# An edge list sorted and scattered in three parts instead of one, and row degrees counted by TensorE instead of VectorE

## The diff under test

The edges come in as 125 partitions of 1650 columns. They are now taken in three parts by columns: columns 0 to 1023, 1024 to 1535 and 1536 to 1649. Each part is sorted by itself, in a network of 128 x 1024, 128 x 512 and 128 x 128; the part of 512 goes first, then that of 128, then that of 1024. The first part is scattered plainly, the others with an indirect DMA that adds to what is in A. The parts take 500, 112 and 1000 indirect DMAs. GpSimd starts a part when its list is there and all DMAs of the part before have landed. Progress is told by the last part alone, 8 DMAs to a turn, and up to three turns are under way. The sorts of the parts follow each other on VectorE without a pause, and layer norm and mixing come behind all three.

In layer 0 `count` is gone from VectorE. TensorE multiplies a 128 x 128 block of fp16 ones with each of the 49 column tiles of A in a half group and adds up in one PSUM bank, ahead of the sums with the same tiles.

```diff
-F = 2048
-F_ACT = 3 * F // 4
-BITS, ROW_BITS = 18, 11
+PART_BITS = 7
+PARTS = [(512, 1024, 512, 0), (128, 1536, EC - 1536, 512), (1024, 0, 1024, 640)]
+WMAX = max(w for w, _, _, _ in PARTS)
+ROWS_OF = [-(-EP * n // w) for w, _, n, _ in PARTS]
+TURNS = ROWS_OF[-1]
...
+            def scatter(i, q, arrived):
+                w, _, _, at = PARTS[i]
+                for m in range(w // P):
+                    col = at + m * P + q
+                    nc.gpsimd.indirect_dma_start(A, bass.IndirectOffsetOnAxis(ap=addr[:, col:col + 1], axis=0),
+                                                 cnt16[:, col:col + 1], None,
+                                                 compute_op=ALU.bypass if i == 0 else ALU.add).then_inc(scat[arrived], 16)
+                    sent[arrived] += 16
+
+            for i, (w, _, _, _) in enumerate(PARTS):
+                pool.wait_ge(lists_ready, 2 * i + 2)
+                for s in range(3):
+                    ge(pool, scat[s], sent[s])
+                last = i == len(PARTS) - 1
+                per = 1 if last else 2 * WMAX // w
+                for turn in range(-(-ROWS_OF[i] // per)):
+                    s = turn % 3
+                    if turn >= 3:
+                        pool.wait_ge(scat[s], sent[s])
+                        if last:
+                            pool.sem_inc(landed, 1)
+                    for q in range(turn * per, min((turn + 1) * per, ROWS_OF[i])):
+                        scatter(i, q, s)
...
+            def sort_part(i):
+                w, lo, n, at = PARTS[i]
+                rb = row_bits(w)
...
+                for k in range(1, rb + PART_BITS + 1):
+                    if k > rb:
+                        for half in (0, 1):
+                            turned_over(keys[1 - a[0]])
...
+                    for b in range(min(k, rb) - 1, -1, -1):
+                        exchange(1 << b)
...
+            for i in range(len(PARTS)):
+                sort_part(i)
...
-                        for u in range(TG):
-                            dve.wait_ge(a_in[u], along(lambda g_: 16 * PASSES[l, g_, b][3][u] + 16, g, lo))
-                            of_u = inv[:, cols] if u == 0 else mean[:, u % 2, :]
-                            nc.vector.reduce_sum(of_u, a_ring[:, u, :, :].rearrange("p c r -> p r c"), AX).then_inc(a_counted, 1)
...
                         pe.wait_ge(a_in[u], along(lambda g_: 16 * PASSES[l, g_, b][3][u] + 16, g, lo))
+                        if l == 0:
+                            for cc in range(TG):
+                                last = nc.tensor.matmul(ps_cnt[b][:, 0:HR], ones16[:], a_ring[:, u, cc, :],
+                                                        start=(u == 0 and cc == 0), stop=(u == TG - 1 and cc == TG - 1))
+                            if u == TG - 1:
+                                last.then_inc(cnt_done, 1)
...
-                        pe.wait_ge(cnt_ready, 2 * g + b + 1)
-                        nc.tensor.matmul(ps_cnt[b][:, 0:HR], ones_f[:], inv[:, b * HR:(b + 1) * HR],
-                                         start=True, stop=True).then_inc(cnt_done, 1)
```

More of the change, by code:

```diff
@@ L30, with row_bits, act_share, first_home @@
 KEY_PAD = 0x44000000
-EW_BITS = 7
-EW = -(-EC // (1 << EW_BITS)) << EW_BITS
-SPARE = 7168
[L34 to L38, removed]
+PARTS = [(512, 1024, 512, 0), (128, 1536, EC - 1536, 512), (1024, 0, 1024, 640)]
+WMAX = max(w for w, _, _, _ in PARTS)
+LISTS = sum(w for w, _, _, _ in PARTS)
+ROWS_OF = [-(-EP * n // w) for w, _, n, _ in PARTS]
+LAST_W = PARTS[-1][0]
+TURNS = ROWS_OF[-1]
+SPARE = 7168
+A_ROWS = SPARE + (P * WMAX >> CB)
+def row_bits(w):
+    return w.bit_length() - 1
+def act_share(w):
+    return 3 * w // 4 if w >= 4 * P else 0
+def first_home(w):
+    bits = row_bits(w) + PART_BITS
+    return (bits * (bits + 1) // 2 + 2 * PART_BITS) % 2
+def home_at_turns(w):
+    rb, a = row_bits(w), first_home(w)
+    a = (a + rb * (rb + 1) // 2) % 2
+    homes = []
+    for k in range(rb + 1, rb + PART_BITS + 1):
+        for stages in (k - rb, rb):
+            homes.append(a)
+            a = (a + 1 + stages) % 2
+    assert a == 0
+    return homes
+TURN_OVERS = 2 * PART_BITS + 2
 EARLY = [(3, 0), (3, 1), (4, 0), (4, 1), (5, 0), (5, 1), (6, 0)]
@@ L86, in passes @@
     order += [(1, g, b, range(known(g, b), TG)) for g in range(TG) for b in range(2)]
-    table, n, last, loads, counted = {}, 0, [0] * TG, [0] * TG, [0] * TG
+    table, n, last, loads = {}, 0, [0] * TG, [0] * TG
     for l, g, b, us in order:
-        table[l, g, b] = (us, n, list(last), list(loads), list(counted))
+        table[l, g, b] = (us, n, list(last), list(loads))
         for u in us:
-            if l == 0:
-                counted[u] = TG * (2 * g + b) + u + 1
             n += 1
@@ L154, in build @@
         a_ring = arena[:, ZW:].bitcast(f16).rearrange("p (u c r) -> p u c r", u=TG, c=TG)
-        addr = sb("addr", [P, F], i32)
-        cnt16 = sb("cnt16", [P, F], f16)
+        addr = sb("addr", [P, LISTS], i32)
+        cnt16 = sb("cnt16", [P, LISTS], f16)
         gws = sb("gws", [P, 2, 4, EXPERTS * D], f16)
@@ L169, in build @@
         ident16 = sb("ident16", [P, P], f16)
+        ones16 = sb("ones16", [P, P], f16)
         eps = sb("eps", [P, 1], f32)
@@ L186, in build @@
         c = Carver(arena)
-        keys = [c(F), c(F)]
+        keys = [c(WMAX), c(WMAX)]
         src_in, dst_in = c(EC, i32), c(EC, i32)
-        pos, spare, same, run, tmp = c(F), c(F, i32), c(F, i32), c(F), c(F, i32)
+        pos = [c(w) for w, _, _, _ in PARTS]
+        spare, same, run, tmp = c(WMAX, i32), c(WMAX, i32), c(WMAX), c(WMAX, i32)
         qid, qbit, qxor, sgn = c(1, i32), c(9, i32), c(8, i32), c(9)
@@ L315, in bank @@
             return ps[:, b:b + n, :].rearrange("p b c -> p (b c)")
-        ps_sort, ps_carry = bank(0, 4), bank(4)
+        ps_for_act, ps_for_dve, ps_carry = bank(0, 2), bank(2), bank(4)
         ps_kv = [bank(0, 2), bank(2, 2)]
@@ L361, in _ @@
             sp.dma_start(envb_sb[:], envb).then_inc(small_in, 16)
-            sp.wait_ge(sorted_s, 1)
-            sp.dma_start(edge_next[0:P - 1, :], keys[0][1:P, 0:1]).then_inc(carry_s, 16)
-            sp.dma_start(edge_prev[1:P, :], keys[0][0:P - 1, F - 1:F]).then_inc(carry_s, 16)
+            for i, (w, _, _, _) in enumerate(PARTS):
+                sp.wait_ge(sorted_s, 3 * i + 1)
+                sp.dma_start(edge_next[0:P - 1, :], keys[0][1:P, 0:1]).then_inc(carry_s, 16)
+                sp.dma_start(edge_prev[1:P, :], keys[0][0:P - 1, w - 1:w]).then_inc(carry_s, 16)
             sp.wait_ge(early_free, 1)
@@ L515, in _ @@
             nc.gpsimd.iota(qid, pattern=[[0, 1]], base=0, channel_multiplier=1).then_inc(consts, 1)
-            nc.gpsimd.iota(pos, pattern=[[1, F]], base=0, channel_multiplier=F,
-                           allow_small_or_imprecise_dtypes=True).then_inc(consts, 1)
-            nc.gpsimd.iota(same, pattern=[[1, F]], base=0, channel_multiplier=F).then_inc(consts, 1)
+            nc.gpsimd.iota(same, pattern=[[1, WMAX]], base=0, channel_multiplier=WMAX).then_inc(consts, 1)
+            for i, (w, _, _, _) in enumerate(PARTS):
+                nc.gpsimd.iota(pos[i], pattern=[[1, w]], base=0, channel_multiplier=w,
+                               allow_small_or_imprecise_dtypes=True).then_inc(consts, 1)
             nc.gpsimd.affine_select(out=tri[:], in_=ones_f[:], compare_op=ALU.is_ge, fill=0.0, base=0,
@@ L524, in _ @@
             pool.wait_ge(a_zeroed, 16 * (NT + 2))
[L525 to L544, removed]
+            sent = [0, 0, 0]
+            def scatter(i, q, arrived):
[6 more added lines that the diff above has]
+                    sent[arrived] += 16
+            for i, (w, _, _, _) in enumerate(PARTS):
+                pool.wait_ge(lists_ready, 2 * i + 2)
[11 more added lines that the diff above has]
+                        scatter(i, q, s)
+            for turn in range(TURNS - 3, TURNS):
+                pool.wait_ge(scat[turn % 3], sent[turn % 3])
+                pool.sem_inc(landed, 1)
             pool.sem_inc(landed, 1)
@@ L629, in _ @@
                 act.dma_start(rows_[NP:NP + P, :], zero_rows.bitcast(f32)[:, 0:D]).then_inc(a_zeroed, 16)
[L630 to L641, removed]
+            for i, (w, _, _, at) in enumerate(PARTS):
+                cut = act_share(w)
+                if not cut:
+                    continue
+                into = [keys[1 - a] for a in home_at_turns(w)] + [run, cnt16[:, at:at + w]]
+                for n, turned_over in enumerate(into):
+                    act.wait_ge(tposed, 2 * (TURN_OVERS * i + n) + 1)
+                    nc.scalar.copy(turned_over[:, 0:cut], ps_for_act[:, 0:cut]).then_inc(act_copied, 1)
             act.wait_ge(a_zeroed, 16 * (NT + 2))
@@ L841, in _ @@
             link(nc.vector.tensor_scalar(src_in[0:EP, :], src_in[0:EP, :], CB, KEY_BASE, ALU.logical_shift_left, ALU.bitwise_or))
```

(185 more changed lines are left out.)

48 lines of the change are left out of this document (5 added, 43 removed).

## The program it belongs to

```python
def reference(x, src, dst, ...):                       # x: 6250 nodes x 256, src/dst: 206250 edges
    z = xn = layernorm(x)
    for l in range(2):
        w = softmax(z @ envW[l] + envb[l])             # 4 experts
        cnt = segment_sum(ones, src, N)                # degree of each row
        agg = segment_sum(z[dst], src, N) / maximum(cnt, 1)[:, None]
        z = relu(einsum('nk,nko->no', w, einsum('nd,kdo->nko', concat([agg, z]), W[l]) + z[:, None, :]))
    x = x + z + mixing(xn)                             # k,v heads, dots = k^T v, q @ dots, output matrix
    return x + ffn_of_top_half(layernorm(x))           # router weight, top k, gelu MLP, scatter back
```

## Baseline

| | |
|---|---|
| time, median of 3 runs | 3498.47 us (3490.48 to 3499.7) |
| profiled execution, its own time | 3499.76 us |
| its span | 3497.7 us |
| TensorE matmul busy | 2214.2 us (63%) |
| VectorE busy | 1935.8 us (55%) |
| GpSimd busy | 1678.8 us (48%) |
| share of the chain that ended last: GpSimd, TensorE, VectorE, issue | 45%, 20%, 17%, 16% |
| DMA, mean over the span | 100 GB/s |

### Profiler output for the unedited kernel

One profiled execution on the slowest core, in us unless ns is written; L12 is line 12 of the kernel. 1 busy time (PEld: TensorE's weight loads), 2 busy tenths in 40 slices (PEclk: granted clock), 3 DMA queues, 4 the chain that ended last, 5 costly groups with the idle time before them and its releaser, 6 DMA issues.

```text
span 3497.7 us, 33851 instructions
## 1 busy us (share of the span) xinstructions
PE 2214.2 (63%) x11465; PEld 1209.5 (35%) x11465; DVE 1935.8 (55%) x2665; ACT 403.5 (12%) x757; POOL 1678.8 (48%) x1718
## 2 busy tenths in 40 slices
PE   0011103888668766154585749589876999989288
PEld 0011102444534333022233324344432444444266
DVE  7988896555467756153260623416145355563765
ACT  0000001444001000000000000000000111120032
POOL 0000006777777777777777777777771000000253
PEclk9975556999889888577787979799987999999589
DMA  9920002222552211203133233324423444332121
GB/s 402 426 93 0 0 0 87 64 68 64 180 169 86 76 39 41 70 8 95 43 111 120 73 109 84 119 63 144 132 56 127 129 142 134 105 120 83 35 65 49
DMA packets 329084, 350.95 MB, mean 100 GB/s; under 512 B 66209, under 2 KB 314785, under 8 KB 322050
## 3 DMA queue, kind: packets, MB, share of 16 engines
q1 hardware_dynamic: 255620, 247.67, 22.6%
q10 hardware_dynamic: 18158, 91.36, 6.3%
q0 software_dynamic: 55184, 10.35, 2.0%
HBM read 222.06 MB, written 127.15 MB: 100 GB/s over the span
## 4 chain that ended last, share of the span: by engine, by line
POOL 45%; PE 20%; DVE 17%; issue 16%; DMA 1%; ACT 0%; DVEq 0%; POOLq 0%; SPq 0%; ACTq 0%
POOL A L531 45%; PE ps L1467 8%; PE ps L1400 6%; DVE arena L866 6%; DVE arena L868 5%; PE ps L1540 2%; PE ps L1529 2%; PE ps L1300 2%; DVE mean L1086 1%; DMA arena<-in_dst 1%; PE ps L1508 1%; DVE acc L1135 0%; PE ps L1436 0%; DMA A<-cnt,addr 0%; DVE arena L882 0%
## 5 line engine op out<-in xcount | busy, mean ns | idle before, releaser
L531 POOL DMA_INDIRECT A<-cnt,addr x1612 | 1575.4, 977 | 1056.4 <-DVE cnt L944 537.1
L1400 PE MATMUL ps<-arena,zs 128*128 128x448 f16 x2744 | 546.9, 363 | 398.0 <-DMA arena<-A 398.0
L1400 PEld LDWEIGHTS ps<-arena,zs 128*128 128x128 f16 x2744 | 273.7, 100 | 666.2 <-issue 310.4
L1086 DVE TENSOR_REDUCE mean<-arena 128x448 f32<-128x3136 f16 x84 | 462.4, 5505 | 2.9
L1300 PE MATMUL ps<-ident,arena 128*128 128x128 f32 x256 | 57.2, 414 | 441.4 <-DVEq L908 364.6
L1423 PE MATMUL ps<-arena 128*128 128x448 f16 x1680 | 318.9, 352 | 0.0
L1135 DVE SCALAR_TENSOR_TENSOR acc<-ps,wts,acc 128x256 f32<-128x256 f32 x392 | 189.6, 484 | 212.5 <-PE ps L1467 200.2
L549 POOL IOTA arena<- 128x49 f32 x1 | 0.2, 181 | 592.9 <-PE ps L1467 592.9
L1467 PE MATMUL ps<-gws,zT 128*128 128x512 f16 x1176 | 281.5, 395 | 0.0
L1086 DVE TENSOR_REDUCE inv<-arena 128x448 f32<-128x3136 f16 x14 | 77.3, 5520 | 366.8 <-DMA arena<-A 366.5
L1467 PE MATMUL ps<-gws,aggT 128*128 128x512 f16 x1176 | 265.3, 379 | 2.3 <-DVE aggT L1121 2.3
(11 more groups left out here) (234 smaller groups left out, 2123.9 us busy)
## 6 DMA issues: line engine op xcount, KB each, us to landing
arena<-A SPq DMA_DIRECT2D x196, 784.0 KB, 5.6
A<-zs ACTq DMA_DIRECT2D x49, 1568.0 KB, 32.6
A<-cnt,addr POOLq DMA_INDIRECT x1612, 2.1
z_in<-zd SPq DMA_DIRECT2D x98, 128.0 KB, 5.0
arena<-in_x SPq DMA_DIRECT2D x49, 128.0 KB, 2.2
zd<-arena SPq DMA_DIRECT2D x49, 128.0 KB, 1.7
xTd<-arena SPq DMA_DIRECT2D x49, 128.0 KB, 1.7
zd<-zn ACTq DMA_DIRECT2D x49, 128.0 KB, 1.7
```

The source lines that it names most:

```text
L531: nc.gpsimd.indirect_dma_start(A, bass.IndirectOffsetOnAxis(ap=addr[:, at:at + 1], axis=0), cnt16[:, at:at + 1], None).then_inc(arrived, 16)
L1086: nc.vector.reduce_sum(of_u, a_ring[:, u, :, :].rearrange("p c r -> p r c"), AX).then_inc(a_counted, 1)
L1400: last = nc.tensor.matmul(ps_agg[b][half][:, 0:HR], zs[:, ct, part_, half * P:(half + 1) * P], a_ring[:, u, cc, :], start=(ct == us[0] * T ...
```

## A guess before measuring

Bound by GpSimd's scatter until group 3 arrives near 1695 us, then by TensorE for 895 us; with small stalls layer 0 ends near 2605 us, about 118 us before 2723 us, giving 3380 us, between 3310 and 3485 us.

## Timing with the edit

The edit cost 10.9% of the run time.

The changed kernel takes 3879.2 us (3878.1 to 3883.2) against 3498.6 us before in the same comparison: a ratio of 1.1095, with a 95% interval of 1.1076 to 1.1115. It is slower by 381 us. The profiled execution has a span of 3878.0 us, against 3497.7 us.

A forecast was written before the change was run, and what follows sets the result against it.

The forecast's parts named there:

- An adding call was taken to cost what a plain one does: GpSimd's scatter in layer 0: adding indirect DMAs assumed to cost the same as plain ones, 1.30 us for each of 1612 calls.
- the way to the slower side: Scatter: adding calls cost 0.45 us more for each of 1112, scatter ends about 2825 us, kernel about 3590 us; slower: chance 0.13.
- Scatter starts at 210 us: Start of layer 0: first part's stages (114 us), set-up, turn-overs and list take about 210 us; scatter starts some 330 us earlier.
- The later sorts: VectorE's sorts of the other two parts, about 95 and 290 us, were to hide behind the first scatter's 650 us.
- The scatter ends near 2325 us: End of GpSimd's scatter in layer 0: still 1612 calls, ending near 2325 us instead of about 2647 us.
- TensorE becomes the bound from group 3 on and layer 0 ends near 2605 us: Second half of layer 0: from near 1695 us TensorE has 895 us of work, 72 us per half group plus early sums.
- The count on VectorE leaves the path, for 10 us of TensorE a half group: Layer 0's count: VectorE's count leaves the path; 49 new count products cost TensorE 10 us per half group.

## Looking back

### Why the prediction was wrong

The main cause: 1112 of the 1612 scatters became adding indirect DMAs, and GpSimd needs 1.86 us for an adding one against 1.27 us for a plain one. GpSimd's calls are the chain that ends last until layer 0 is over, so 1112 x 0.587 = 653 us fall on the path, more than the 256 us that the earlier start brings. With the adding taken out of the changed kernel and nothing else touched, it took 3379.0 us instead of 3879.2 us; with adding put into the kernel before, that took 4416.7 us instead of 3494.0 us.

Step by step, against a forecast of 3380 us with 3310 to 3485 us as its range:

- **An adding call was taken to cost what a plain one does.** This is the step that failed. The prediction had the condition in words and gave 3590 us as the way to the slower side, at a chance of 0.13, but no row of the kernel before had an adding call in it, and the sum needed that price 1112 times. The price is 0.587 us a call. It is on GpSimd itself and no backlog of transfers (what GpSimd does in that time stays open): the first adding call, with all earlier ones landed, already took 1.61 us, and in the kernel before with adding calls the first ones took 1.77, 1.59 and 1.56 us, where the first plain ones took 1.16, 0.96 and 0.97 us. The way to the slower side was also added up too low: it put the end 765 us behind the end of the scatter at 2825 us, but in the kernel before 850 us lie there (2647 to 3498 us), which gives some 3675 us. Layer 1 doesn't start as the scatter ends; the last half group still has to be loaded, summed and multiplied.
- **Scatter starts at 210 us.** It started at 285 us. The stages and their pace were sized well, 0.42 us for 256 elements a half (measured 425 and 417 ns). Missed was a wait of 98 us: the first turn-over of the smaller sort comes at about 77 us, and ScalarE, which copies most of it back, was still issuing the zeroing DMAs until 174 us. In the kernel before the first turn-over came at 197 us and never met this. With that copy moved to VectorE the scatter started at 213 us and the changed kernel took 3809.7 us, 70 us less. Even this start near 210 us has 22 us of waiting for a small DMA in it that the forecast did not name. The later sorts did hide: the third list was ready at 623 us, before the first part was out. It is a side term: even so the kernel is 9.0% slower than before.
- **The scatter ends near 2325 us.** With plain calls the last one was at 2368 us; 43 us behind the forecast after a start 75 us behind it, as the forecast had some 20 us of slack in it and 1.30 us a call, where 1.29 us were measured. With adding calls it was at 3023 us, 387 us behind the 2636 us of the kernel before: 256 us won by the start at 285 instead of 541 us, 653 us lost by the adding, and 10 us less of other waits.
- **TensorE becomes the bound from group 3 on and layer 0 ends near 2605 us.** The mechanism was right for the kernel that was pictured: with plain calls its chain goes over to TensorE at 1743 us, with the first tiles of group 3, and layer 1 begins at 2603 us, 235 us behind the last scatter. That the time, 3379 us, then met the forecast of 3380 us to 1 us is luck: TensorE had the first tiles of group 3 only at 1750 us, 55 us later than forecast, and needed 57 us less from there on (853 us instead of 910 us, or 67 us instead of 72 us a half group, with hardly a stall). In the kernel as it was made it never came to that. A half group of 448 rows then takes about 72 calls, 133 us at 1.86 us each instead of 91 us, TensorE waits 782 us for tiles of A, and layer 1 begins 81 us behind the last scatter. This is also why taking the adding out gives 500 us and not 653 us: behind the scatter TensorE is the next bound, and layer 1 follows the last scatter after 235 us instead of 81 us.
- **The count on VectorE leaves the path, for 10 us of TensorE a half group.** The size was about right (162.6 us for 686 products, 11.6 us a half group) and the effect near nothing: moved alone into the kernel before it brought 6 us (0.17%, interval 0.08% to 0.27%), and its trace has those in the scatter, not at the end of the chain where the count had been. It frees 540 us of an engine that was not the bound.

The two parts of the change that were meant to be weighed, an early start and 163 us of new products on TensorE, together give 115 us to the better. The adding, which is needed only so that three lists can share one matrix, costs 500 us. The kernel that gains the 115 us is no finished one: where an edge stands in two parts, it leaves one of the counts out.

The Trainium skill, "DMA: Bandwidth & Descriptors", section "Rules for kernel authors", says that an accumulating DMA beside another access of the same bytes has to wait for the earlier DMA's semaphore, or a write is lost. The changed kernel does wait between its parts; no run here left that out. GpSimd stands still for 2.0 us before the second part, where the trace names the plain scatters as what it waited for, and for 11.9 us before the third, where it names nothing, though the list had been there since 623 us. With plain calls in all parts these waits were still in the kernel (2.0 and 10.9 us), and it took 3379.0 us; so they are not what was lost.

### What to carry to other kernels

When a change swaps the kind of an instruction on the engine that sets the end, multiply the price of the new kind by its count before anything else; if no trace has that price, measure it on a single part first, for here 0.587 us times 1112 outweighed all that was gained. To split a list for an earlier start was worth its while here only with parts written plainly (115 us faster, against 381 us slower with adding). When work is moved forward in time, look at what every engine that takes part in it is doing at the new time, ScalarE's issue of long DMAs among it: here that held back the first list by 72 us.

### What the runs showed of the hardware

- An indirect DMA of 128 fp16 elements from SBUF to device memory holds GpSimd for 0.97 us when it writes and for 1.55 us when it adds, at a pace of 1.27 and 1.86 us a call. Other traffic moved neither much: adding calls took 1.56 us (1555 to 1563 ns) in stretches with a DMA share of 0.24 to 0.58; plain ones took 0.97 to 0.98 us at a share of 0.02 to 0.43, and 1.02 us in one stretch at 0.68.
- The queue's records show the kind as well: 55,184 packets with all 1612 calls plain, 179,728 with 1112 of them adding, 235,728 with all adding. Both steps are exactly 112 packets more per adding call (124,544 / 1112 and 180,544 / 1612), with the same 10.35 MB. It would fit that GpSimd's 0.58 us more is the time to write what is behind these packets, but that is not shown: no run here varied the number of elements, so it also stays open whether the price goes by element or by call.
- The Trainium skill, "DMA: Bandwidth & Descriptors", section "SWDGE vs HWDGE vs iDMA", states that accumulating during a DMA can only be issued by GpSimd; no run here tried another engine.
- ScalarE's issue of the 49 DMAs that zero A (1568 KB each) took 157.6 us, 3.2 us each, and its first copy ran only behind them and two more, at 175.5 us, though VectorE had waited for it since about 77 us.
- Whether adding calls slow other transfers is not shown. From issue to landing, loads of a 784 KB piece of A took a median of 5.6, 5.6 and 6.1 us in the three kernels with plain calls alone (before, all parts plain, TensorE counting) and 7.4, 5.9 and 6.0 us in those with adding calls (changed, without ScalarE's first copies, all calls adding).
